# VectorE's one-hot operations in another order: multiplications and scalar comparisons in turns

### What is the reference?

```
h   = max(layernorm(x), 0)
m   = relu([h[src], edge_attr] @ W1 + b1) @ W2 + b2
agg = segment_sum(m, dst)
x   = x + relu([h, agg] @ U1 + c1) @ U2 + c2
h   = max(layernorm(x), 0)
x   = x + segment_sum(h[src] * edge_weight[:, None], dst)
```

### Which lines change?

In the function that makes a quad, the low-key comparison moves in front of the wait for TensorE, and the four scalar comparisons no longer stand together: each of the three multiplications is preceded by one, and the fourth comes last. The signal that the quad is made goes out behind that last comparison. The operations, their sizes and their number stay.

```
             def make_quad(q):
                 g, t = q // 2, q % 2 * 4
+
+                def keys_of(u):
+                    return dve.tensor_scalar(hot_key[q % 2][:, u, :], iota_key[:, :], key[:, g, t + u:t + u + 1], None,
+                                             ALU.is_equal)
+
+                dve.tensor_tensor(hot_eq[q % 2], iota_lo[:, :, :], over(lo[:, g, t:t + 4], P),
+                                  ALU.is_equal).then_inc(eq_made, 1)
                 wait_count(dve, tile_built, 4 * (q - 1))
-                dve.tensor_tensor(hot_eq[q % 2], iota_lo[:, :, :], over(lo[:, g, t:t + 4], P), ALU.is_equal).then_inc(eq_made, 1)
-                for u in range(4):
-                    dve.tensor_scalar(hot_key[q % 2][:, u, :], iota_key[:, :], key[:, g, t + u:t + u + 1], None,
-                                      ALU.is_equal)
-                dve.wait_ge(eq_made, q + 1)
                 for k in range(PARTS):
-                    last = dve.tensor_tensor(hot_w[q % 2][k], hot_eq[q % 2], over(part[k][:, g, t:t + 4], P), ALU.mult)
-                last.then_inc(quad_made, 1)
+                    keys_of(k)
+                    if k == 0:
+                        dve.wait_ge(eq_made, q + 1)
+                    dve.tensor_tensor(hot_w[q % 2][k], hot_eq[q % 2], over(part[k][:, g, t:t + 4], P), ALU.mult)
+                keys_of(PARTS).then_inc(quad_made, 1)
```

### What does the profiler show before the change?

How to read it: one execution, slowest core, us unless ns; L and a number is a source line. 1 busy time by engine, 2 the same in 40 slices (tenths; PEclk the granted TensorE clock), 3 DMA queues, 4 the chain that set the end, 5 groups by cost and what they waited for, 6 DMA issues and landing times.

```text
span 2398.1 us, 52846 instructions
## 1 busy us (share of the span) xinstructions
PE 1876.4 (78%) x18955; PEld 1544.8 (64%) x18955; DVE 1568.9 (65%) x4908; ACT 941.8 (39%) x2268; POOL 1716.2 (72%) x1663
## 2 busy tenths in 40 slices
PE   5766567766867687677768888887888888899898
PEld 4545445555655566566657766776776777677787
DVE  6866556666766666666667667676776766677444
ACT  3344334434434444444444344444444443444100
POOL 7777777777777777777777777777777777777000
PEclk9688878888888898889889989998999999899999
DMA  3454556655754595478548756875876677376797
GB/s 93 117 172 152 167 158 190 201 154 165 240 183 146 147 274 175 135 204 260 160 129 252 227 146 181 233 215 160 217 210 167 170 209 213 100 204 179 239 372 268
DMA packets 552329, 454.72 MB, mean 190 GB/s; under 512 B 286130, under 2 KB 500258, under 8 KB 548480
## 3 DMA queue, kind: packets, MB, share of 16 engines
q1 hardware_dynamic: 492968, 394.02, 52.4%
q0 software_dynamic: 52064, 53.17, 10.5%
q10 hardware_dynamic: 7032, 4.08, 0.7%
HBM read 278.99 MB, written 172.09 MB: 188 GB/s over the span
## 4 chain that ended last, share of the span: by engine, by line
POOL 70%; issue 21%; PE 7%; DMA 2%; DVE 1%; SPq 0%; ACT 0%; DVEq 0%; POOLq 0%
POOL rows L751 70%; PE pair L1192 3%; PE pair L1200 1%; PE pair L1210 1%; DMA x_all<-in_x_dram 1%; PE pair L1004 1%; DMA stage<-tail 0%; DMA stage<-adjacency 0%; DVE mean L1305 0%; PE pair L1218 0%; PE pair L992 0%; PE pair L1107 0%; DVE hot L1323 0%; DMA rows<-table,idx 0%; DMA table<-h 0%
## 5 line engine op out<-in xcount | busy, mean ns | idle before, releaser
L751 POOL DMA_INDIRECT rows<-table,idx x1616 | 1668.6, 1033 | 507.7 <-issue 492.3
L865 ACT COPY stage<-pair 128x300 f32<-128x300 f32 x1616 | 622.3, 415 | 701.2 <-PE pair L1093 696.6
L1093 PE MATMUL pair<-bld 128*128 128x300 bf16 x4848 | 809.2, 324 | 6.7 <-DVE bld L1516 4.5
L1093 PEld LDWEIGHTS pair<-bld 128*128 128x128 bf16 x4848 | 567.4, 122 | 194.8 <-issue 31.9
L1065 PE MATMUL pair<-w1b,rings 128*128 128x128 f32 x1616 | 296.6, 341 | 464.1 <-DVE rings L1486 463.8
L1065 PEld LDWEIGHTS pair<-w1b,rings 128*128 128x128 f32 x1616 | 255.1, 240 | 512.9 <-DVE rings L1486 511.6
L1486 DVE TENSOR_TENSOR rings<-rows,pair 128x512 f32<-128x512 f32 x202 | 138.7, 687 | 531.6 <-DMA rows<-table,idx 530.7
L1516 DVE TENSOR_TENSOR bld<-bld,part 128x512 bf16<-128x512 bf16 x1212 | 433.8, 411 | 0.0
L1512 DVE TENSOR_SCALAR bld<-iota_key,key 128x300 bf16<-128x300 f16 x1616 | 386.4, 301 | 0.0
L856 ACT ACTIVATE rings<-rings 128x512 f32<-128x512 f32 x202 | 127.9, 633 | 372.5 <-DVE rings L1486 372.4
L1510 DVE TENSOR_TENSOR bld<-iota_lo,lo 128x512 bf16<-128x512 f16 x404 | 170.3, 421 | 139.7 <-PE pair L1093 135.0
(11 more groups left out here) (157 smaller groups left out, 993.7 us busy)
## 6 DMA issues: line engine op xcount, KB each, us to landing
late_piece<-adjacency SPq DMA_DIRECT2D x207, 480.0 KB
rings<-in_edge_attr_dram SPq DMA_DIRECT2D x202, 256.0 KB
adjacency<-stage SPq DMA_DIRECT2D x28, 1080.0 KB
rows<-table,idx POOLq DMA_INDIRECT x1616
tail<-stage SPq DMA_DIRECT2D x202, 120.0 KB
stage<-tail SPq DMA_DIRECT2D x50, 480.0 KB, 9.3
adjacency<-stage SPq DMA_DIRECT2D x20, 960.0 KB
stage<-adjacency SPq DMA_DIRECT2D x36, 480.0 KB, 8.8
```

The lines of the kernel that those rows point to most:

```text
L751: pool.indirect_dma_start(out=rows[:, slot, t, :], out_offset=None, in_=table, in_offset=bass.IndirectOffsetOnAxis(ap=idx[:, g, t:t + 1], ...
L865: act.copy(tiles[:, g % STAGE, :, t * WT:(t + 1) * WT], build_bank[i % 3][:, 0:KEYS].rearrange("p (h w) -> p h w", w=WT)).then_inc(tile_ke ...
L1093: last = pe.matmul(build_bank[i % 3][:, 0:KEYS], hot_w[q % 2][k][:, :, u], hot_key[q % 2][:, u, :], start=(k == 0), stop=(k == PARTS - 1))
```

### What were the times without the change?

| what | before |
|---|---|
| median time | 2394.0 us (2391.52 to 2398.51) |
| profiled execution, its own time | 2400.03 us |
| its span | 2398.1 us |
| TensorE busy | 1876.4 us, 78% |
| VectorE busy | 1568.9 us, 65% |
| GpSimd (POOL) busy | 1716.2 us, 72% |
| ScalarE busy | 941.8 us, 39% |
| first and last gather start | 64.2 us, 2224.1 us |
| mean granted TensorE clock | 0.886 |

### What happened to the run time?

The edit saved 4.0% of the run time.

The changed kernel took 2303.67 us (median, 2296.22 to 2305.29) against 2397.48 us (the median of 8 runs of the kernel before, of which the 2394.0 us above is the first three): a ratio of 0.960, 95% interval 0.9582 to 0.9618.

A forecast was written before the change was run, and what follows sets the result against it. GpSimd's back-to-back gathers were taken to bound the kernel, with some 147 us of waiting inside them. Long holds giving back 18 to 32 us, less 3 us for more meetings, came to about 22 us: 2372 us, range 2344 to 2398 us.

The forecast's parts named there:

- The long holds: Gathers over 1.36 us, held across adjoining two-source operations: cut to 0.2 to 0.4 us each, giving back 18 to 32 us.
- the short holds: Shorter waits inside gathers, the larger part: they stay, and operations spread wider may meet a few more gathers, 3 us.
- the other side that the prediction named: Operations spread singly meet one gather more per group, 0.2 us each, 40 us, ending at about 2412 us; slower 0.14.

The follow-up runs named there:

- the two runs with fillers in the new order: The changed kernel with a small reduction, result unused, behind each scalar comparison: 2302.1 us with 8 elements, 2391.09 us with 112.

### Why was the prediction wrong: one term too small, one missing?

**The main cause.** The change gains 94 us because GpSimd's gathers, 67 to 70% of the chain that ended last, wait 97 us less inside themselves for VectorE's two-source operations, that is the quads' multiplications and low-key comparisons, which read two tensors (the gathers' time above their 0.94 us floor: 147 us before, 51 us after). It has two parts of similar size. The first is that no two such operations adjoin. With a small reduction put between them in the old order, the waiting fell to 94 us and the time to 2350.8 us (ratio 0.977). The second is that alternating scalar comparisons bring VectorE into the gathers' rhythm; with it the waiting is 51 us instead of 94 and the ratio 0.960 instead of 0.977. Up to 17 of these 43 us may be owed to the distance between the operations and not to the rhythm (the last paragraph of this part).

**Right: what bounds the kernel and where the gain could lie.** The prediction said that the chain is gathers and that the 147 us inside them are all that the change can touch. The page's gather line fell by 98.7 us, the last gather starts 97.2 us earlier, and the stretch behind it is unchanged (172.7 us against 174.0). The Trainium skill (SBUF — State Buffer, "Who interferes with whom") says that a VectorE operation with two SBUF inputs contends with a GpSimd instruction that reads SBUF, and its section "Summary: rules for kernel authors" that the second to issue is blocked until the first finishes; the trace agrees, with a gather of 2.28 us that ends 0.82 us behind the last of four such operations.

**Too small: the long holds.** The prediction counted 28 of 667 gathers over 1.36 us in four stretches, left each a remainder of 0.2 to 0.4 us, and came to 18 to 32 us. In the whole trace there were 77 of them with 66 us above the floor. With the multiplications separated in the old order 6 were left with 7 us, while the waits of 1.04 to 1.36 us grew by only about 5 us: separation alone took 53 us off the waiting. Scaling the four stretches up gives 28 / 667 x 1616 = 68 gathers and 46 us, so the sample was 20 us short. The remainder was as far off: 68 gathers with 0.2 to 0.4 us left each would still wait 14 to 27 us, and the waits of that size grew by about 5 us, from 279 gathers to 305.

**Missing: the short holds.** The prediction let them stay, since "eight operations per group still hold the same time", and added 3 us for more meetings. That takes the moments at which gathers start as independent of VectorE. They are not. After the change the scalar comparison that begins about 0.53 us after a gather's start waits for that gather: it takes 0.48 us instead of about 0.3. Of the comparisons of 0.40 us and more (642 after the change, 122 before) the middle half ended 0.059 to 0.062 us behind a gather's end. A multiplication and a comparison take 0.335 + 0.207 us from start to start, two pairs 1.08 us; with that wait they take 1.25 us, the distance from one gather's start to the next. While this lasts each gather reaches the point at which it can be held, some 0.12 us after its start (an estimate from the ends of held gathers), while a comparison runs. Gathers that a two-source operation met at that point fell from 442 to 210. At random moments about 500 would be met (an estimate: 1616 operations of 0.394 us in the 2063 us of the gathers, times 1616 gathers). Waits of 1.04 to 1.36 us fell from 279 with 69 us to 174 with 34 us. The price is paid by VectorE: 70 ns more per comparison, 80 us more busy time, off the chain.

**Shown by spoiling the rhythm.** With a reduction behind each comparison that stretched two pairs to 1.44 us, still no two of these operations adjoined, but 715 gathers were met, the waiting was 135 us, and the time 2391 us, the ratio to before 0.9986. Here VectorE's period is above the gathers' 1.25 us, and the gathers are drawn into its step: 593 waits of 1.04 to 1.36 us, with 114 us, cost almost what the long ones did. That is the other side that the prediction named (more gathers met), and it is real. So this run shows that separation alone does not decide, and that the two periods do; it does not show what the change would gain with no step at all. The nearest to that is the small reduction in the old order, with 487 gathers met, about the number at random, and 94 us of waiting. A short reduction in the same place, two pairs still within 1.25 us, kept the full gain (2302.1 us).

**Without effect: the low-key comparison in front of the wait for TensorE.** Moved alone it left the time at 2405.3 us (one run) beside 2405.8 before; with it put back behind the wait the rest of the change ran in 2300.1 us.

**Left open.** Why a waiting gather is let in between two adjoining operations in some cases (1.20 us at 1212.77 us before) and only behind the last of four in others (2.28 us) is not shown. Nor was the comparison replaced by one that does not wait for GpSimd at the same length; that its wait makes the rhythm rests on where the lengthened comparisons end and on the two runs with fillers in the new order. A reduction behind each multiplication of the old order, which moves the next operation by about as much as a comparison does, gave 2334 us, 77 us of waiting and 368 gathers met: less than at random. So up to 17 us may come from the distance, or from a weaker step that needs no waiting comparison; no run separates these.

### What carries over to other kernels?

Where one engine's stream of equal operations sets the end and another engine holds it up, list the long members of the stream, find the other engine's operations that end a fixed time before they do, and do not let these adjoin. Then compare the two periods: here a loop that waits for the stream, and whose own period was a little under the stream's (1.08 us to 1.25), fell into step and met it seldom, while one a little over it (1.44 us) met it more often than by chance and made the stream pay. Before costing a spread of blocking operations by chance meetings, see which side waits, and whether its natural period is shorter.

### What did the runs show of the hardware that was not expected?

Waiting between the two engines goes both ways: the 128x300 comparison from f16 to bf16, 0.29 us alone, took 0.48 us beside a gather, while a gather starting beside it kept 0.94 us. The comparison does not wait for every part of a gather: those that began in a gather's first 0.3 us took 0.29 us (median) and were done about 0.6 us before it ended. The Trainium skill (SBUF — State Buffer, "Who interferes with whom") counts scalar operations of VectorE in a two-port mode among those that contend with GpSimd, whoever issues first holding the port for the whole instruction; that the comparison can wait agrees, though no run here shows in which mode it ran. That a gather holds the port for its whole length does not agree with the comparisons begun early in one, and that comparisons hold up the gathers is hardly seen: 614 gathers reached their point beside one, and no two-source operation of a quad, after the change, with 3 us of waiting in all.

A small reduction is a cheap spacer: 8 elements took 0.16 us but moved the next operation by only 0.07 us, and 112 elements by 0.18 us.
